# Decoder layer on eight cores: unpadded q and k projections with two heads per row tile, loads and orders rearranged

### Which function is being tuned?

```python
# 1: attention over the last 128 keys, and over 64 of the first 128 keys, chosen per query
xn = layernorm(x)
q, k, v = heads(xn @ wq + bq), heads(xn @ wk + bk), heads(xn @ wv + bv)
idx = relu((xn @ wqi + bqi) @ (xn[:, :128] @ wki + bki).T)
top = top_k(idx, 64)                       # which of the first 128 keys each query sees
x = x + softmax([q . k[top], q . k[128:]] / 4) @ [v[top], v[128:]] @ wo + bo
# 2: three dilated causal attentions merged by their log sums; q and k rotated by xpos tables
x = x + dilated_attention(layernorm(x), ctx, ctx)
# 3: two of eight low-rank experts per token (rank 16)
x = x + sum over chosen e of gate_e * (layernorm(x) @ A_e) @ B_e
```

### What does the change do?

The q and k weights are stored without padding (256 x 256 each). Their columns are ordered so that one row tile of 32 holds two heads, of parity 0 and 1 (units 0 and 1). A projection of one batch is one step with 4 matmuls, where it was two steps with 8 in all. ScalarE then copies the result twice, once for each parity, with a per-row scale of ones and zeros that blanks the other head's rows; the maximum's row sits in the blanked half (row 0 for unit 1). The number and shape of the copies and of the later score matmuls stay. The loads keep their queue (SyncE's), and their order changes: wq ahead of wk, v ahead of ctx. The fill of ones and of the pads goes from VectorE to GpSimd. The orders of all engines and the banks are new.

```diff
-COUNT_ROWS = slice(DH + 1, DH + 5)
+PARITIES = 2
...
-        ("load_w", "k"), ("load_w", "q"), ("load_ctx",), ("load_pads",), ("load_v",), ("load_tri",), ("load_late",),
+        ("load_w", "q"), ("load_w", "k"), ("load_v",), ("load_ctx",), ("load_rope",), ("load_pads",), ("load_tri",),
+        ("load_bo",), ("load_wo",), ("load_wb",), ("m_load", 1, 0, 0, 0), ("m_load", 1, 0, 0, 1),
...
     "gpsimd": [
-        ("setup",), ("tables",), ("root", 1, 0, 0), ("root", 1, 0, 1), ("root", 1, 1, 0), ("root", 1, 1, 1),
+        ("setup",), ("tables",), ("fill_ones",), ("root", 1, 0, 0), ("root", 1, 0, 1), ("root", 1, 1, 0),
+        ("root", 1, 1, 1), ("rotate_sin", "k", 0, 0), ("rotate_sin", "k", 0, 1), ("rotate_sin", "k", 1, 0),
+        ("fill", "k", 0), ("fill", "q", 1), ("rotate_sin", "k", 1, 1), ("fill", "k", 1), ("fill", "q", 0),
+        ("x_bias", 0), ("rotate_cos", 1), ("rotate_sum", "k", 1, 0), ("rotate_sum", "k", 1, 1), ("x_bias", 1),
...
     "vector": [
-        ("fill_ones",), ("ln_stats", 1, 0, 0), ("ln_stats", 1, 0, 1), ("ln_apply", 1, 0, 0), ("ln_stats", 1, 1, 0),
-        ("ln_apply", 1, 0, 1), ("ln_stats", 1, 1, 1), ("ln_apply", 1, 1, 0), ("ln_apply", 1, 1, 1),
-        ("topk_max", 0, 0, 0), ("fill", "k", 0), ("topk_replace", 0, 0, 0), ("topk_max", 0, 0, 1),
-        ("topk_replace", 0, 0, 1), ("fill", "k", 1), ("fill", "q", 0), ("topk_max", 0, 0, 2),
-        ("topk_replace", 0, 0, 2), ("fill", "q", 1), ("topk_max", 0, 0, 3), ("topk_replace", 0, 0, 3),
-        ("topk_max", 0, 0, 4), ("topk_replace", 0, 0, 4), ("topk_max", 0, 0, 5), ("topk_replace", 0, 0, 5),
-        ("topk_max", 0, 0, 6), ("topk_replace", 0, 0, 6), ("topk_max", 0, 0, 7), ("topk_replace", 0, 0, 7),
-        ("mask", 0, 0), ("topk_max", 0, 1, 0), ("topk_replace", 0, 1, 0), ("topk_max", 0, 1, 1),
-        ("maxima", 1, 0, 0, 0, 0), ("maxima", 1, 0, 0, 0, 1), ("topk_replace", 0, 1, 1), ("topk_max", 0, 1, 2),
+        ("ln_stats", 1, 0, 0), ("ln_stats", 1, 0, 1), ("ln_apply", 1, 0, 0), ("ln_stats", 1, 1, 0),
+        ("ln_stats", 1, 1, 1), ("ln_apply", 1, 0, 1), ("ln_apply", 1, 1, 0), ("ln_apply", 1, 1, 1),
+        ("topk_max", 0, 0, 0), ("topk_replace", 0, 0, 0), ("topk_max", 0, 0, 1), ("topk_replace", 0, 0, 1),
+        ("topk_max", 0, 0, 2), ("topk_max", 0, 1, 0), ("topk_replace", 0, 0, 2), ("topk_replace", 0, 1, 0),
+        ("topk_max", 0, 0, 3), ("topk_max", 0, 1, 1), ("topk_replace", 0, 0, 3), ("topk_replace", 0, 1, 1),
+        ("topk_max", 0, 0, 4), ("topk_max", 0, 1, 2), ("topk_replace", 0, 1, 2), ("topk_replace", 0, 0, 4),
+        ("topk_max", 0, 0, 5), ("topk_max", 0, 1, 3), ("topk_replace", 0, 1, 3), ("topk_replace", 0, 0, 5),
+        ("topk_max", 0, 1, 4), ("topk_max", 0, 0, 6), ("topk_replace", 0, 0, 6), ("center",), ("topk_max", 0, 0, 7),
+        ("topk_replace", 0, 0, 7), ("topk_replace", 0, 1, 4), ("mask", 0, 0), ("topk_max", 0, 1, 5),
+        ("topk_replace", 0, 1, 5), ("topk_max", 0, 1, 6), ("bias_sum",), ("topk_replace", 0, 1, 6),
+        ("topk_max", 0, 1, 7), ("maxima", 1, 0, 0, 0, 0), ("maxima", 1, 0, 0, 0, 1), ("topk_replace", 0, 1, 7),
...
     "tensor": [
-        ("keep_warm", 9), ("xn_turn", 0, 0), ("xn_turn", 0, 1), ("idx_project", 0, 0), ("project", "k", 0, 0),
-        ("idx_scores", 0, 0), ("xn_turn", 1, 0), ("idx_project", 0, 1), ("project", "q", 0, 0), ("idx_scores", 0, 1),
-        ("idx_project", 1, 0), ("project", "q", 0, 1), ("turn", "k", 1, 0), ("project", "k", 0, 1),
-        ("turn", "k", 0, 0), ("maxima", 1, 0, 0, 0), ("project_v", 0), ("turn", "k", 1, 1), ("xn_turn", 1, 1),
-        ("m_turn", 1, 0, 0, 0), ("maxima", 1, 0, 0, 1), ("mask_turn", 0, 0), ("idx_scores", 1, 0),
-        ("project", "q", 1, 0), ("project", "q", 1, 1), ("scores", 1, 0, 0, 0), ("project", "k", 1, 0),
-        ("project", "k", 1, 1), ("maxima", 1, 1, 0, 0), ("project_v", 1), ("maxima", 1, 1, 0, 1),
-        ("m_turn", 1, 0, 0, 1), ("idx_project", 1, 1), ("values", 1, 0, 0, 0), ("mask_turn", 1, 0),
+        ("keep_warm", 9), ("xn_turn", 0, 0), ("idx_project", 0, 0), ("xn_turn", 0, 1), ("xn_turn", 1, 0),
+        ("idx_scores", 0, 0), ("idx_project", 0, 1), ("xn_turn", 1, 1), ("idx_project", 1, 0), ("idx_scores", 0, 1),
+        ("idx_project", 1, 1), ("project", "q", 0), ("project", "q", 1), ("project", "k", 0), ("center_w",),
+        ("project_v", 0), ("bias_w",), ("mask_turn", 0, 0), ("maxima", 1, 0, 0, 0), ("project", "k", 1),
+        ("maxima", 1, 0, 0, 1), ("m_turn", 1, 0, 0, 0), ("idx_scores", 1, 0), ("project_v", 1), ("turn", "k", 1, 0),
+        ("turn", "k", 1, 1), ("m_turn", 1, 0, 0, 1), ("maxima", 1, 0, 1, 0), ("scores", 1, 0, 0, 0),
+        ("turn", "k", 0, 0), ("turn", "k", 0, 1), ("scores", 1, 0, 0, 1), ("values", 1, 0, 0, 0),
...
-        wqk_sb = sb("wqk_sb", [P, HALVES, 2, GROUPS * P])
+        wqk_sb = sb("wqk_sb", [P, HALVES, 2, DIM])
...
+        rows_of = [biases_sb[:, 2 * GROUPS + HALVES + 1 + u:2 * GROUPS + HALVES + 2 + u] for u in range(PARITIES)]
...
             def m_load(a, b, t, u):
                 sp.wait_ge(m_out_done[b], nth_unit(a, t, u))
-                sp.dma_start(feat[f"q{a}"][b][MAX_ROW::TILE, PER_UNIT * u:PER_UNIT * (u + 1), tile_of(t)],
+                at = 0 if a == 1 and u == 1 else MAX_ROW
+                sp.dma_start(feat[f"q{a}"][b][at::TILE, PER_UNIT * u:PER_UNIT * (u + 1), tile_of(t)],
                              m_rows[a][b][:, t, u, :]).then_inc(m_loaded[unit(t, u)][b], 16)
...
+            def fill_ones():
+                for v in (*vals[1], *vals[2]):
+                    ins = pool.memset(v[:, :, :, DH:], 1.0)
+                ins.then_inc(ones_done, 1)
...
             def project_out(t, b, u):
                 once(bias_loaded, 16)
-                act.wait_ge(raw_ready[t + "1"][b], u + 1)
-                src = bank_of("project", t, b, u)
+                act.wait_ge(raw_ready[t + "1"][b], 1)
+                src = bank_of("project", t, b)
                 for n, g in enumerate(groups_of(u)):
                     ins = act.activation(feat[t + "1"][b][:, g, :], src[:, n * SEQ:(n + 1) * SEQ], ACT.Identity,
-                                         bias=b_of[t][:, g:g + 1])
+                                         bias=b_of[t][:, g:g + 1], scale=rows_of[u])
                 ins.then_inc(feat_done[t + "1"][b], 1)
...
-            def project(t, b, u):
-                dst = take_bank(("project", t, b, u), feat_done[t + "1"][b], u + 1)
+            def project(t, b):
+                dst = take_bank(("project", t, b), feat_done[t + "1"][b], PARITIES)
                 once(w_loaded[t], 16)
                 pe.wait_ge(ft_done[b], nth_norm(1, TT - 1))
-                for n, g in enumerate(groups_of(u)):
+                for n in range(HALVES):
                     for f in range(HALVES):
-                        ins = pe.matmul(dst[:, n * SEQ:(n + 1) * SEQ], wqk_sb[:, f, "qk".index(t), g * P:(g + 1) * P],
+                        ins = pe.matmul(dst[:, n * SEQ:(n + 1) * SEQ], wqk_sb[:, f, "qk".index(t), n * P:(n + 1) * P],
                                         xnT[b][:, f, :], start=(f == 0), stop=(f == 1))
                 ins.then_inc(raw_ready[t + "1"][b], 1)
...
-    def padded(w):
-        apart = np.zeros((*w.shape[:-1], HEADS, TILE), np.float32)
-        apart[..., 0:DH] = w.reshape(*w.shape[:-1], HEADS, DH)
-        return apart
+    def by_tile(w):
+
+        w = w.reshape(*w.shape[:-1], PARITIES, HALVES, TILES, DH)
+        return np.moveaxis(w, -4, -2).reshape(*w.shape[:-4], DIM)
 
     bi = np.concatenate([g[a + "wqi_b"], g[a + "wki_b"]])[:, None]
-    bq, bk = padded(g[a + "wq_b"]), padded(g[a + "wk_b"])
-    bk[:, MAX_ROW] = 1.0
-    columns = [v.reshape(-1, P).T for v in (bq, bk, g[a + "wv_b"])]
+    rows = (np.arange(P)[:, None] // DH % PARITIES == np.arange(PARITIES)).astype(np.float32)
+    b_of = {}
+    for t in ("wq_b", "wk_b"):
+        apart = np.zeros((GROUPS, TILES, PARITIES, DH), np.float32)
+        for grp in range(GROUPS):
+            apart[grp, :, grp // PER_UNIT] = g[a + t].reshape(GROUPS, TILES, DH)[grp]
+            if t == "wk_b":
+                apart[grp, :, 1 - grp // PER_UNIT, 0] = 1.0
+        b_of[t] = apart.reshape(GROUPS, P).T
     arrays = dict(
         x=g["x"], ctx=g["ctx_1024"], wi=np.concatenate([g[a + "wqi_w"], g[a + "wki_w"]], axis=1),
-        biases=np.concatenate([*columns, bi], axis=1),
-        wqk=np.stack([padded(g[a + "wq_w"]).reshape(DIM, -1), padded(g[a + "wk_w"]).reshape(DIM, -1)], axis=1),
+        biases=np.concatenate([b_of["wq_b"], b_of["wk_b"], g[a + "wv_b"].reshape(HALVES, P).T, bi, rows], axis=1),
+        wqk=np.stack([by_tile(g[a + "wq_w"]), by_tile(g[a + "wk_w"])], axis=1),
```

More of the change, by code:

```diff
@@ L69 @@
+        ("gate_norm", 0, 0), ("gate_norm", 1, 0), ("root", 3, 0, 1), ("root", 3, 1, 1), ("gate_norm", 0, 1),
+        ("gate_norm", 1, 1),
     ],
     "scalar": [
[L71 to L74, removed]
@@ new lines @@
+        ("m_out", 2, 0, 0, 0), ("m_out", 2, 0, 0, 1), ("of_out", 1, 1), ("m_out", 2, 1, 0, 0),
```

(69 more changed lines are left out.)

176 lines of the change are left out of this document (83 added, 93 removed), and 6 rows, old and new, of the table BANKS_TAKEN.

### What does the profiler show before the change?

How to read it: one execution, slowest core, us unless ns; L and a number is a source line. 1 busy time by engine, 2 the same in 40 slices (tenths; PEclk the granted TensorE clock), 3 DMA queues, 4 the chain that set the end, 5 groups by cost and what they waited for, 6 DMA issues and landing times.

```text
span 122.4 us, 3595 instructions; the slowest of 8 cores (119.8 to 122.4 us)
## 1 busy us (share of the span) xinstructions
PE 103.4 (84%) x1393; PEld 73.6 (60%) x1393; DVE 86.5 (71%) x242; ACT 69.3 (57%) x143; POOL 44.8 (37%) x105
## 2 busy tenths in 40 slices
...
DMA packets 4111, 4.36 MB, mean 36 GB/s; under 512 B 512, under 2 KB 3456, under 8 KB 4096
## 3 DMA queue, kind: packets, MB, share of 16 engines
...
...
## 4 chain that ended last, share of the span: by engine, by line
PE 58%; DVE 19%; issue 11%; ACT 4%; DMA 3%; POOL 1%; SPq 1%; DVEq 0%; ACTq 0%
PE pair L809 16%; PE pair L943 10%; PE pair L849 6%; DVE neg_max_b L697 4%; PE pair L918 4%; ACT expo_b L602 4%; PE pair L967 3%; PE pair L888 3%; PE pair L859 3%; DMA x_in_b<-in_x 3%; DVE work_b L684 2%; PE pair L907 2%; PE pair L952 2%; PE pair L868 2%; DVE max_b L680 2%
## 5 line engine op out<-in xcount | busy, mean ns | idle before, releaser
L697 DVE TENSOR_REDUCE neg_max_b<-pair 128x4 f32<-128x1024 f32 (+1 forms) x32 | 33.6, 1082 | 8.0 <-PE pair L809 7.9
L602 ACT ACTIVATE expo_b<-pair 128x1024 f32<-128x1024 f32 (+1 forms) x32 | 27.7, 912 | 14.4 <-PE pair L809 14.4
L849 PE MATMUL pair<-xnT_b,wqk_sb 128*128 128x256 f32 x64 | 16.9, 416 | 3.5 <-DMA wqk_sb<-in_wqk 3.5
L809 PE MATMUL pair<-feat_q_b,feat_k_b 32*128 32x128 f32 x448 | 17.5, 290 | 1.5 <-ACT expo_b L602 0.8
L809 PEld LDWEIGHTS pair<-feat_q_b,feat_k_b 32*128 32x128 f32 x448 | 14.5, 190 | 5.0 <-issue 4.5
L943 PE MATMUL pair<-expo_b,vals_b 128*32 128x128 f32 x448 | 16.2, 286 | 0.9 <-ACT expo_b L602 0.9
L849 PEld LDWEIGHTS pair<-xnT_b,wqk_sb 128*128 128x128 f32 x64 | 12.8, 208 | 5.6 <-issue 3.7
L680 DVE MAX8 max_b<-work_b 128x8 f32<-128x128 f32 x32 | 9.0, 290 | 7.9 <-issue 7.2
L943 PEld LDWEIGHTS pair<-expo_b,vals_b 128*32 128x32 f32 x448 | 11.8, 113 | 3.7 <-ACT expo_b L602 1.4
L514 POOL TENSOR_SCALAR_AFFINE_SELECT expo_b<-expo_b 128x512 f32<-128x512 f32 x16 | 9.9, 638 | 8.8 <-ACT expo_b L602 8.7
L454 POOL TENSOR_TENSOR var_eps_b<-mv_b,eps_t 128x1 f32<-128x1 f32 x12 | 2.5, 205 | 28.7 <-DVE mv_b L662 28.7
...
## 6 DMA issues: line engine op xcount, KB each, us to landing
...
feat_q_b<-m_rows_b SPq DMA_DIRECT2D x16, 4.0 KB
```

The lines of the kernel that those rows point to most:

```text
L602: act.activation(expo[b][:, slot_of(a, t, u), 2 * pr:2 * pr + 2, 0:width], pair_of(("scores", a, b, t, u), pr)[:, :, 0:width], ACT.Exp, sc ...
L697: dve.tensor_reduce(dst, src, AX.X, ALU.max, negate=True).then_inc(mx_done[b], 1)
L809: return pe.matmul(dst, lhsT, rhs, start=start, stop=stop, tile_position=(TILE * i, 0), skip_group_check=True)
L849: ins = pe.matmul(dst[:, n * SEQ:(n + 1) * SEQ], wqk_sb[:, f, "qk".index(t), g * P:(g + 1) * P], xnT[b][:, f, :], start=(f == 0), stop=(f ...
```

### How long did it take before?

| | |
|---|---|
| median of 3 runs | 123.65 us (123.36 to 123.81) |
| the profiled execution | 124.14 us, span of its slowest core 122.4 us |
| spans of the eight cores | 119.8 to 122.4 us |
| TensorE matmul busy | 103.4 us (84%), 1393 instructions |
| VectorE busy | 86.5 us (71%) |
| ScalarE busy | 69.3 us (57%) |
| GpSimd busy | 44.8 us (37%) |
| chain that ended last | TensorE 58%, VectorE 19%, issue 11%, ScalarE 4%, DMA 3% |

### What did the forecast say?

TensorE was taken as the limit, VectorE close behind. Terms of 5.5 + 3.5 + 2.9 = 11.9 us at most were cut to roughly 8 by VectorE: 123.65 to about 115.7, with clock loss 116.0 us, range 112.0 to 120.0.

### What happened to the run time?

The kernel now needs 6.2% less time.

| | before | after |
|---|---|---|
| median, beside each other on one chip | 123.50 us (123.19 to 123.81, 4 runs) | 115.82 us (115.81 to 115.94, 4 runs) |
| ratio | | 0.9383, 95% interval 0.9338 to 0.9428 |
| spans of the eight cores, profiled execution | 119.8 to 122.4 us | 111.0 to 114.1 us |
| mean granted clock of the cores | 0.930 to 0.978 | 0.952 to 0.991 |
| last start of the first layer's sum x1, median core, profiled execution | 82.3 us | 75.3 us |

The time lies inside the forecast range and 0.2 us from its middle. Of the 8.6 us that the profiled execution's median core gains up to y, 7.0 are there when layer 1 is done.

A forecast was written before the change was run, and what follows sets the result against it.

The forecast's parts named there:

- TensorE sets the pace almost without a gap, VectorE is close behind.: Chain from 25.1 to about 66 us: TensorE busy 9.09 to 9.90 of every 10 us from 20 to 50, VectorE 27.5 of 30.
- 16 passes are left, 48 go, 10.9 us.: First layer's q and k projections: 64 matmuls at 228 ns become 16, and the 48 removed are worth 10.9 us of TensorE.
- Of the two 3.65 us pieces on the chain a quarter stays, and part moves ahead of the mask: 5.5 us.: Projections in the chain after 25.1 us: a quarter of 2 x 3.65 us left, part ahead of the first mask; 5.5 us gained.
- The top-k starts 3.5 us earlier, worth 3.5 us.: Before 25.1 us: index work first and half-length weights remove TensorE's wqk wait, so top-k starts about 3.5 us before 16.6.
- Pad copies to GpSimd, 2.9 us.: Between VectorE's top-k rounds: pad copies of 1.52 + 0.37 + 0.66 + 0.34 us go to GpSimd, gaining 2.9 us.
- ScalarE's 16 projection copies keep their size.: ScalarE's projection copies: said to keep their sizes, like the scores, exponentials and values; no time was put on them.
- VectorE takes over at about 8 us.: VectorE gains 6.4 us and has 2.5 us of slack between 20 and 50 us, so it limits the gain to roughly 8 us.
- the three terms: Gains summed to 11.9 us at most: projections on the chain 5.5, earlier top-k 3.5, pad copies 2.9.
- A TensorE with less to do could keep the low clock longer.: Granted clock, 0.68 from 10 to 20 us, could stay low longer; a little more lost, from about 115.7 to 116.0 us.

### Why the number was right, and the reasons only in part

The main cause of the gain of 7.7 us (123.50 to 115.82 us) is that two changes meet. Half of the projection passes went, 32 for 64 at 228 ns each, 7.3 us of TensorE; and the new orders have a second masked unit ready when TensorE needs it, with the second mask in order of time at 28.9 us where it was 38.9, on the slowest cores. Both are needed: with the second mask put off to 36.3 us, and no work added, the kernel took 122.2 us; with the unpadded projections alone in the old orders it took 127.0 us (125.0 in its best execution), no faster than before. Four kernels that share the scaled copies, the merged projection steps and the smaller loads show what each is worth with and without the other:

| | 64 passes (each projection computed twice) | 32 passes |
|---|---|---|
| old orders | 128.7 us | 127.0 us (best 125.0) |
| new orders | 122.6 us | 115.8 us (the kernel after) |

The new orders are worth 6.0 us at 64 passes and 11.2 us (9.1 from the best execution) at 32. Halving the passes is worth 1.7 us (up to 3.7) in the old orders and 6.8 us in the new. (The four were not all timed on one chip; the kernel before took 123.5 to 123.9 us beside each.) The top left kernel has the passes and the orders of the kernel before, and is 4.8 us slower: that is the price, in the old orders, of what the change added beside the passes, the scaled copies and the merged steps.

- **"TensorE sets the pace almost without a gap, VectorE is close behind."** Right as a reading of the rows, wrong as a price. In the old orders the two engines reached batch 1's first unit together: VectorE's mask was done at 39.1 us, TensorE's projections at 39.28. The projections were filler while the top-k of two tiles ran. With the filler halved TensorE waited 3.01 us there instead, for the mask (38.1 us) and for ScalarE's copy of k (38.2 us).
- **"16 passes are left, 48 go, 10.9 us."** Miscounted. A trace row is half of an f32 matmul instruction, and the projection lost half of its instructions: 32 rows are left and 7.3 us go.
- **"Of the two 3.65 us pieces on the chain a quarter stays, and part moves ahead of the mask: 5.5 us."** The measured difference is nearly that, 7.30 - 1.92 = 5.4 us, but made otherwise: q (1.74 us after) moved ahead of the mask and k was halved. In the old orders the same passes were worth 1.7 us, and less than the rest of the unpadding cost; in the new ones doubling them cost 6.8 us.
- **"The top-k starts 3.5 us earlier, worth 3.5 us."** It started 5.8 us earlier on the profiled core (16.60 to 10.80 us), and that counts only in part. With one projection put back ahead of the index scores, so that the top-k started 2.3 us later on the median core (11.9 for 9.6 us), that core's first mask came no later (19.8 for 20.1 us) and its span grew by 0.5 us; VectorE has slack there, as it waits 1.79 us for the centering in the kernel after. The time of the slowest core grew by 1.8 us, to 117.6 us.
- **"Pad copies to GpSimd, 2.9 us."** Worth nothing measurable: with the fills back on VectorE the kernel took 116.0 us.
- **"ScalarE's 16 projection copies keep their size."** Their shape, but not their time: each took 0.1 us more with the scale, and their steps were merged. The forecast put nothing for that. In the old orders the two cost 4.8 us, as the square of four kernels shows; what they cost in the new orders no run tells.
- **"VectorE takes over at about 8 us."** The cut from 11.9 to 8 us landed on the measured gain by luck, as errors cancelled: two of the three terms were too large and ScalarE's part was missing. VectorE's share of the chain did rise (19 to 24%), but ScalarE's rose more (4 to 13%) and wasn't in the forecast: its copies and casts of the projections hold the first masked maxima until 23.5 us, 1.6 us after the first mask was done. That an earlier top-k and a lighter VectorE brought so little there fits with it.
- **"A TensorE with less to do could keep the low clock longer."** It went the other way in the kernel after (mean granted clock 0.952 to 0.991, before 0.930 to 0.978), as the index work and the projections now stand in one row: from 10 to 20 us TensorE is busy 8.3 to 10.0 us at a granted clock of 1.00 on all eight cores, where it had 6.6 to 9.2 us at 0.66 to 1.00. It came true where the work was cut or delayed without an order to match: 0.63 from 20 to 30 us with unpadded projections in the old orders, and 0.66 from 30 to 40 us behind the 5.41 us wait for the late mask. The Trainium skill, "TensorE: Matmul & The Clock Gate", section "HAM oscillation — how this bites in real kernels", tells of a kernel whose every wait for data is followed by matmuls at the lower clock; the wait of 5.41 us here and the mask matmuls after it (1.01 us for 0.60) agree.

What stays open: how the 4.8 us that the unpadding costs in the old orders, with the passes left at 64, divide among the merged projection steps, the dearer copies and the lower clock behind TensorE's waits (0.66 to 0.83 from 20 to 30 us); whether the smaller loads are worth anything (the run with the old width gave 117.9 us, 115.8 to 118.4); and which part of the new second half brings the last 1.6 us of the median core's 8.6.
